# Attention with a gated feed-forward: the maxima's rows copied by VectorE, adjacent queries, context loaded from SyncE, three stacked blocks in DRAM

### What does this kernel compute?

```python
q = split_heads(layernorm(x) @ Wq + bq)          # 16 heads of 32
k = split_heads(ctx @ Wk + bk)
v = split_heads(ctx @ Wv + bv)
scores = einsum('bhqd,bhkd->bhqk', q, k) / sqrt(32)
attn = softmax(where(mask, -1e15, scores))
x = x + tanh(g_xattn) * (einsum('bhqk,bhkd->bhqd', attn, v).merge_heads() @ Wo + bo)
x = x + tanh(g_ffn) * ffn(layernorm(x))          # untouched by the change
```

### Which lines change?

The third block is written to DRAM too (the half that stands twice is stored from one source into two blocks; the other in a second transfer), and each head's stack is read in one transfer for the queries and one for the keys, instead of two each. The stacks become 128 rows high; the last 32 rows of the queries hold the maxima's halves, each repeated 16 times, against 2/32 in the keys' last rows, and VectorE copies them there in four copies a head, in place of two DMAs from SyncE. Tile t holds the adjacent queries t*128 to t*128+127 instead of every fourth. The loads of the context's tiles, the store of the first result tile and the load of x's first tile move from GpSimd's to SyncE's queue.

```diff
-    KS = MROW + 2
+    KS = P
-        nm_rows = sb("nm_rows", [P, TT * HD], F32R)
+        nm_rows = sb("nm_rows", [P, TT * HD])
-        stacks = nc.dram_tensor("a_stacks", (2, 2, 2, P, T), F32, kind="Internal").ap()
+        stacks = nc.dram_tensor("a_stacks", (2, 2, BLK, P, T), F32, kind="Internal").ap()
...
-            22: [("ct", 3, A), ("wo", 2, B, 9, ALL), ("q", 0, C, 0, 2)], 23: [("q", 0, C, 2, 8)],
-            24: [("sums", 1, B), ("ct", 0, A), ("q", 0, C, 8, ALL)], 25: [("wo", 3, B, 0, 9)],
+            22: [("ct", 3, A), ("wo", 2, B, 9, ALL)], 23: [("q", 0, C, 0, 7)],
+            24: [("sums", 1, B), ("ct", 0, A), ("q", 0, C, 7, ALL)], 25: [("wo", 3, B, 0, 9)],
...
+        ON_SP = {7: [("store", 0), ("x", 0), ("ctx", 1)], 8: [("ctx", 2), ("ctx", 3)], 10: [("ctx", 0)]}
...
-            6: [("bias", 1)], 10: [("lower", 3)], 13: [("rstd", 1, TT)], 16: [("store", 0)], 17: [("x", 0), ("ctx", 1)],
-            18: [("ctx", 2)], 19: [("ctx", 3)], 20: [("store", 1), ("rstd", 0, 1)], 21: [("res", 2)],
-            22: [("bias", 2), ("ctx", 0)], 24: [("store", 2)], 25: [("res", 3)], 26: [("bias", 3)], 28: [("store", 3)],
+            6: [("bias", 1)], 10: [("lower", 3)], 13: [("rstd", 1, TT)], 19: [("rstd", 0, 1)], 20: [("store", 1)], 21: [("res", 2)],
+            22: [("bias", 2)], 24: [("store", 2)], 25: [("res", 3)], 26: [("bias", 3)], 28: [("store", 3)],
...
             def take_to_dram(n, kind, g):
...
-                sp.dma_start(stacks[g % 2, is_k].rearrange("b p t -> p b t"), both[:].bitcast(F32)).then_inc(staged, 16)
+                to = stacks[g % 2, is_k]
+                twice = to[0:BLK:2] if is_k else to[0:2]
+                sp.dma_start(twice.rearrange("b p t -> p b t"),
+                             stage[0].bitcast(F32).unsqueeze(1).to_broadcast([P, 2, T])).then_inc(staged, 16)
+                sp.dma_start(to[1 if is_k else 2], stage[1].bitcast(F32)).then_inc(staged, 16)
             def stack_head(n, h):
...
-                q, k = stacks[g % 2, 0, :, head], stacks[g % 2, 1, :, head]
-                sp.dma_start(q_stack[:2 * HD, j].bitcast(F32), q[0:1].to_broadcast([2, HD, T])).then_inc(stacked[j], 16)
-                sp.dma_start(k_stack[:2 * HD, j].bitcast(F32), k).then_inc(stacked[j], 16)
-                sp.dma_start(q_stack[2 * HD:MROW, j].bitcast(F32), q[1]).then_inc(stacked[j], 16)
-                sp.dma_start(k_stack[2 * HD:MROW, j].bitcast(F32), k[0]).then_inc(stacked[j], 16)
-
-            def maxima_rows(n, h):
-
-                j = h % G
-                wait_apart(sp, nm_turned, n_head(n, h))
-                for half in range(2):
-                    to = q_stack[MROW + half:MROW + half + 1, j].bitcast(F32).rearrange("p (b q) -> p b q", b=G)
-                    sp.dma_start(to, nm_rows[half * (HD // 2)::HD].bitcast(F32)).then_inc(nm_in[j], 16)
+                sp.dma_start(q_stack[:MROW, j].bitcast(F32), stacks[g % 2, 0, :, head]).then_inc(stacked[j], 16)
+                sp.dma_start(k_stack[:MROW, j].bitcast(F32), stacks[g % 2, 1, :, head]).then_inc(stacked[j], 16)
...
             def body(i, prev, cur, nxt):
                 for h in range(H):
...
-                    if cur:
-                        maxima_rows(i, h)
...
+                    for kind, t in ON_SP.get(h, ()):
+                        n = batch_of(kind, 2 * h, i, prev, cur, nxt)
...
+                        if kind == "store":
+                            store(n, t)
+                        elif kind == "ctx":
+                            load_ctx(n, t)
+                        elif cur:
+                            load_x(n, t, prev)
...
             def scores(i, h, pair):
...
-                queries = q_stack[:MROW, j].rearrange("p (c t) -> p t c", t=TT)
...
-                    nc.tensor.matmul(psS[:, qt % 2], queries[:, qt], k_stack[:MROW, j],
+                    nc.tensor.matmul(psS[:, qt % 2], q_stack[:MROW, j, qt * P:(qt + 1) * P], k_stack[:MROW, j],
                                      start=True, stop=True).then_inc(s_full, 1)
...
             def maxima_rows(n, h):                      # on VectorE
...
-                before = (h - 1) % G
-                wait(dve, nm_in[before], 32 * (n_group(n, h // G) - (1 if h % G == 0 else 0)))
-                nc.vector.transpose(nm_rows[:].bitcast(F32).rearrange("p (c r t) -> p t c r", c=2, t=TT),
+                nc.vector.transpose(nm_rows[:].rearrange("p (t c r) -> p t c r", c=2, t=TT),
                                     nm_cols[:].bitcast(F32).unsqueeze(3).to_broadcast([P, TT, 2, HD // 2])).then_inc(nm_turned, 1)
+                wait(dve, nm_turned, n_head(n, h))
+                wait(dve, st_full, n_tile(n, h, TT - 1) - TT * G)
+                for b in range(G):
+                    nc.vector.tensor_copy(q_stack[MROW:, h % G].rearrange("p (t b r) -> p b t r", t=TT, b=G)[:, b],
+                                          nm_rows[b * HD:(b + 1) * HD].rearrange("p (t r) -> p t r", t=TT)).then_inc(nm_in, 1)
```

More of the change, by code:

```diff
@@ L127, in attention_phase @@
         nm_hi, nm_lo, nm_turned = sem("nm_hi"), sem("nm_lo"), sem("nm_turned")
-        nm_in = [sem(f"nm_in{j}") for j in range(G)]
+        nm_in = sem("nm_in")
         staged, bo_full = sem("staged"), sem("bo_full")
@@ L202, in attention_phase @@
             13: [("q", 3, C)], 14: [("norm", 1)], 15: [("norm", 2)], 16: [("k", 3, B), ("norm", 3)], 17: [("xt", 1, C)],
-            18: [("xt", 2, B)], 19: [("xt", 3, C)], 20: [("ct", 1, C)], 21: [("ct", 2, A), ("norm", 0)], 22: [("xt", 0, C)],
+            18: [("xt", 2, B)], 19: [("xt", 3, C)], 20: [("ct", 1, C), ("norm", 0)], 21: [("ct", 2, A)], 22: [("xt", 0, C)],
             23: [("ct", 3, A)], 25: [("ct", 0, A), ("q", 0, C)], 28: [("k", 0, C), ("halve", 0)], 29: [("halve", 1)],
@@ L211, in attention_phase @@
             10: [("k", 2, A), ("stats", 2)], 12: [("stats", 3)], 13: [("q", 3, C)], 15: [("invert", 0, C), ("wo", 0, A)],
-            16: [("k", 3, B)], 17: [("scale", 0), ("xt", 1, C)], 18: [("xt", 2, B)],
-            19: [("xt", 3, C), ("wo", 1, A), ("stats", 0)], 20: [("ct", 1, C)], 21: [("ct", 2, A)], 22: [("xt", 0, C)],
+            16: [("k", 3, B)], 17: [("scale", 0), ("xt", 1, C)], 18: [("xt", 2, B), ("stats", 0)],
+            19: [("xt", 3, C), ("wo", 1, A)], 20: [("ct", 1, C)], 21: [("ct", 2, A)], 22: [("xt", 0, C)],
             23: [("ct", 3, A), ("wo", 2, B)], 24: [("invert", 1, B)], 25: [("ct", 0, A), ("q", 0, C), ("scale", 1)],
@@ L272, in _, with load_weights @@
         def _(sp):
[L273 to L280, removed]
+            def load_weights(k):
+                sp.dma_start(pT[:, k], (Wq, Wk, Wv, Wo)[k].rearrange("(t p) n -> p t n", p=P)).then_inc(w_in[k], 16)
+            sp.dma_start(tile[:, 0], x[0, :P]).then_inc(x_loaded[0], 16)
+            load_weights(0)
+            sp.wait_ge(x_loaded[TT - 3], 16)
+            load_weights(1)
             def take_to_dram(n, kind, g):
@@ L286, in take_to_dram @@
                 for j in range(G):
-                    wait_apart(sp, stacked[j], 64 * (n_group(n, g) - 2))
-                sp.dma_start(stacks[g % 2, is_k].rearrange("b p t -> p b t"), both[:].bitcast(F32)).then_inc(staged, 16)
+                    wait_apart(sp, stacked[j], 32 * (n_group(n, g) - 2))
+                to = stacks[g % 2, is_k]
[3 more added lines that the diff above has]
+                sp.dma_start(to[1 if is_k else 2], stage[1].bitcast(F32)).then_inc(staged, 16)
             def stack_head(n, h):
@@ L293, in stack_head, with store, load_x, load_ctx @@
                 if j == 0:
-                    wait_apart(sp, staged, 16 * n_qk(n, g, 1))
+                    wait_apart(sp, staged, 32 * n_qk(n, g, 1))
                 wait_apart(sp, st_full, n_tile(n, h, TT - 1) - TT * G)
                 head = slice(j * HD, (j + 1) * HD)
-                q, k = stacks[g % 2, 0, :, head], stacks[g % 2, 1, :, head]
-                sp.dma_start(q_stack[:2 * HD, j].bitcast(F32), q[0:1].to_broadcast([2, HD, T])).then_inc(stacked[j], 16)
-                sp.dma_start(k_stack[:2 * HD, j].bitcast(F32), k).then_inc(stacked[j], 16)
-                sp.dma_start(q_stack[2 * HD:MROW, j].bitcast(F32), q[1]).then_inc(stacked[j], 16)
-                sp.dma_start(k_stack[2 * HD:MROW, j].bitcast(F32), k[0]).then_inc(stacked[j], 16)
-            def maxima_rows(n, h):
-                j = h % G
-                wait_apart(sp, nm_turned, n_head(n, h))
-                for half in range(2):
-                    to = q_stack[MROW + half:MROW + half + 1, j].bitcast(F32).rearrange("p (b q) -> p b q", b=G)
-                    sp.dma_start(to, nm_rows[half * (HD // 2)::HD].bitcast(F32)).then_inc(nm_in[j], 16)
+                sp.dma_start(q_stack[:MROW, j].bitcast(F32), stacks[g % 2, 0, :, head]).then_inc(stacked[j], 16)
+                sp.dma_start(k_stack[:MROW, j].bitcast(F32), stacks[g % 2, 1, :, head]).then_inc(stacked[j], 16)
+            def store(n, t):
+                wait_apart(sp, wo_evac, n_tok(n, t))
```

(47 more changed lines are left out.)

### What did one profiled run look like?

How to read it: one execution, slowest core, us unless ns; L and a number is a source line. 1 busy time by engine, 2 the same in 40 slices (tenths; PEclk the granted TensorE clock), 3 DMA queues, 4 the chain that set the end, 5 groups by cost and what they waited for, 6 DMA issues and landing times. The chain is left out here.

```text
span 3118.4 us, 49774 instructions
## 1 busy us (share of the span) xinstructions
PE 2769.1 (89%) x12728; PEld 1965.3 (63%) x12728; DVE 1887.3 (61%) x4122; ACT 1980.3 (64%) x3417; POOL 1440.4 (46%) x1403
## 2 busy tenths in 40 slices
PE   5898988989889898898888989884899999999999
PEld 4555555555555555565555655642688888888887
DVE  3665656566566666665656556552765666666664
ACT  3776766667667676676766767662655656656554
POOL 2566666666666666666566666664111010010110
PEclk7999999999999999999999999986999999999999
DMA  4333333333333333333333333321323323323321
GB/s 144 109 114 115 122 110 120 113 116 125 106 119 116 123 119 106 123 113 131 111 109 118 112 112 126 103 93 61 135 95 128 107 89 134 108 81 135 108 91 72
DMA packets 163705, 348.74 MB, mean 112 GB/s; under 512 B 25984, under 2 KB 28032, under 8 KB 163392
## 3 DMA queue, kind: packets, MB, share of 16 engines
q1 hardware_dynamic: 142544, 279.09, 26.3%
q0 software_dynamic: 20976, 67.92, 6.9%
HBM read 245.21 MB, written 100.66 MB: 111 GB/s over the span
## 5 line engine op out<-in xcount | busy, mean ns | idle before, releaser
L771 DVE CUSTOM_DVE_ANT_0 a_unused<-a_psS,a_maskb 128x512 bf16<-128x512 f32 x1024 | 665.3, 687 | 427.1 <-PE a_psS L481 374.5
L653 ACT ACTIVATE a_pT<-a_psX 128x512 f32<-128x512 f32 x1024 | 556.4, 597 | 381.1 <-PE a_psX L491 373.1
L659 ACT ACTIVATE a_psX<-a_maskT 128x512 f32<-128x512 uint8 x1024 | 576.5, 608 | 0.0
L481 PE MATMUL a_psS<-a_k_stack,a_q_stack 96*128 96x512 f32 x1024 | 404.1, 474 | 182.7 <-DMA a_k_stack<-a_stacks 162.3
L414 POOL TENSOR_TENSOR a_psumP<-a_pT 128x512 f32<-128x512 f32 x256 | 329.4, 1287 | 360.0 <-PE a_lin L529 336.3
L481 PEld LDWEIGHTS a_psS<-a_k_stack,a_q_stack 96*128 96x128 f32 x1024 | 284.9, 316 | 306.5 <-issue 213.9
L491 PE MATMUL a_psX<-a_q_stack,a_k_stack 98*128 98x512 f32 x1024 | 360.8, 425 | 13.5 <-ACT a_psX L659 9.8
L417 POOL TENSOR_TENSOR a_psumP<-a_psumP,a_pT 128x512 f32<-128x512 f32 x256 | 329.3, 1286 | 24.8 <-ACT a_pT L653 13.1
L419 POOL TENSOR_TENSOR a_psumP<-a_psumP,a_pT 128x512 f32<-128x512 f32 x256 | 328.0, 1281 | 20.1
L1037 POOL TENSOR_TENSOR f_vare<-f_mv,f_eps_c 128x4 f32<-128x4 f32 x16 | 9.0, 564 | 616.5 <-DVE f_mv L1242 616.5
L519 PE MATMUL a_psC<-a_pT,a_v 128*32 128x512 f32 x2048 | 260.3, 628 | 3.5 <-ACT a_maskT L689 3.5
(11 more groups left out here) (166 smaller groups left out, 5424.0 us busy)
## 6 DMA issues: line engine op xcount, KB each, us to landing
a_stacks<-a_stage SPq DMA_DIRECT2D x128, 512.0 KB, 5.3
f_raw<-in_L_ffn_W SPq DMA_DIRECT2D x128, 512.0 KB, 5.7
a_q_stack<-a_stacks SPq DMA_DIRECT2D x256, 128.0 KB
a_k_stack<-a_stacks SPq DMA_DIRECT2D x256, 128.0 KB
a_tile<-in_x POOLq DMA_DIRECT2D x80, 256.0 KB, 5.6
a_tile<-in_ctx POOLq DMA_DIRECT2D x64, 256.0 KB, 6.0
a_q_stack<-a_stacks SPq DMA_DIRECT2D x256, 64.0 KB
a_k_stack<-a_stacks SPq DMA_DIRECT2D x256, 64.0 KB
```

Of the source, the lines that this page charges most:

```text
L481: nc.tensor.matmul(psS[:, qt % 2], queries[:, qt], k_stack[:MROW, j], start=True, stop=True).then_inc(s_full, 1)
L653: nc.scalar.activation(pT[:, j, kt], psX[:, kt % 2], ACT.Exp).then_inc(exp_done, 1)
L659: nc.scalar.activation(psX[:, kt % 2], maskT[:, kt], ACT.Copy, scale=MASKED).then_inc(seeded, 1)
L771: nc.vector.tensor_tensor_reduce(unused[:, qt % 2], psS[:, qt % 2], maskb[:, qt], -1.0, 3e38, ALU.add, ALU.min, nmax[:, qt:qt + 1]).then_i ...
```

### How fast was the old version?

| what | value |
|---|---|
| median of 2 runs | 3113.16 us |
| the profiled execution's own time | 3119.95 us |
| its span in the profile | 3118.4 us |
| attention, first to last turned scores, about | 70 to 2050 us |
| busy in 1500 to 2050 us: PE, DVE, ACT, POOL | 482.15, 332.28, 372.91, 343.12 us of 550.00 |
| DMA share and rate in that stretch | 0.35, 114 GB/s |
| store of a group's two halves (512 KB), issue to landing | 5.3 us median |
| load of a tile of context (256 KB), issue to landing | 6.0 us median |
| feed-forward, 2120 to 3118 us: PE busy | 943.43 of 998.00 us |

### Faster or slower?

New time over old: 1.061, so slower.

The changed kernel takes 3303.73 us (median of 2, 3299.29 to 3308.18) against 3113.16 us before: ratio 1.061, 95% interval 1.057 to 1.065. It is 190.6 us slower. The last turned scores end at about 2304 us of the span instead of 2113, so all of it lies in the attention; the feed-forward is as long as it was. (The 2050 us given above for the end of the attention before is some 60 us early.)

The account below looks back on a forecast made before the run. The prediction took TensorE, busy 438.44 of 500 us, to bound the attention. Its terms, 90 + 30 - 15 - 25 = 80 us less, gave 3033 us, range 2955 to 3110.

Parts of the forecast that it names:

- TensorE sets the pace: Attention: TensorE, busy 438.44 of 500 us, bounds it; only its idle eighth, about 245 of 1980 us, can be won.
- Four copies at 0.2 us: VectorE's maxima copies in attention: 205 us in all fits its idle 39%, but delays some maxima, 15 us back.
- 1 us from each of 128 stack waits: Scores waiting for a head's stack: two loads issued in about 1.1 us land it about 1 us sooner, 90 us won.
- 30 of 56 us of waits for context: Turns waiting for context tiles: loads no longer stand behind GpSimd's adds, 30 of 56.0 us won.
- Larger stores: Stage's stores grow from 512 to 768 KB; ScalarE waits about 1 us longer each time, more often: 25 us back.
- The strongest way to the other side: Attention: late stores hold ScalarE, copies delay maxima; the 120 gain is eaten, about 60 us added, 3170 us; slower given 0.09.
- the two parts that promised 95 us of gain: Stack loads and stores with three blocks (90 us won, 25 back), and context loads moved to SyncE (30 won).

### Why was the prediction wrong?

The prediction was 3033 us, 80 us faster, with a range of 2955 to 3110; the changed kernel took 3303.73 against 3113.16 us, 190.6 us slower, far outside. The step that failed is the price of VectorE's four copies a head, put at 15 us of the kernel's time.

**The main cause is the form of VectorE's copies.** Four copies a head move the maxima's halves into the stack, 128 float32 to a partition, SBUF to SBUF. A copy that overlaps nothing on GpSimd takes 0.22 us, but the mean of all 1024 is 0.645: when GpSimd is in an add of 128x512 (1.28 us, three a head for the sums over the keys), the copy waits inside the instruction until that add ends. All 444 copies of more than 0.324 us end within 0.10 us after such an add. In one place of the trace four copies take 4.73 us beside four adds back to back, and TensorE then idles 4.02 us for the maximum behind them. VectorE reads the maxima from two banks of scores, so TensorE waits for a bank: its own wait for the maxima before the scores rose from 18 to 279 us. With each copy made by a maximum over an axis of length 1, same engine, place and shapes, each took 0.278 to 0.286 us and the kernel 3135.07 us, which gives back 169 of the 191 us. With the maxima's rows written by DMA again, and tiles of every fourth query as before, it took 3134.57 us. With the copies left as they are and GpSimd's adds cut to 32 columns, the copies took 0.258 us on the mean and the kernel 3118.1 us, 186 us less, where the same cut in the kernel before won only 24.5.

The Trainium skill, SBUF — State Buffer, section Who interferes with whom, describes a lock: where a copy or cast of VectorE runs in a 2-port mode, whichever of it and a GpSimd instruction is issued first holds the shared ports for the whole instruction, and the other waits. The trace agrees on VectorE's side, with copies of up to 1.845 us beside GpSimd's work; the trace names no mode, and GpSimd's adds were no longer with a copy beside them (1.278 us) than without (1.285). By the same section of the Trainium skill, a `tensor_reduce` on this chip never contends. The trace agrees: the reduction took at most 0.286 us beside the same adds.

The kernel before shows the signs. GpSimd was busy 317 of 500 us, and a subtraction of 128x4 on VectorE, also from SBUF to SBUF, has a median of 0.202 us, a longest of 3.3 and this mean (ns, behind the busy time):

```profile
L777 DVE TENSOR_TENSOR a_nm_cols<-a_nmax,a_nm_cols 128x4 fp32r<-128x4 f32 x256 | 122.8, 480 | 169.4 <-ACT a_nm_cols L664 169.3
```

Step by step:

- *TensorE sets the pace, and only its idle eighth, some 245 us, can be won.* True of the kernel before, but it stopped being so: VectorE went from 61 to 84% busy between 1000 and 1500 us and became what scores wait for, and TensorE fell from 88 to 83%.
- *Four copies at 0.2 us, 0.8 us a head, 205 us in all, which fit into VectorE's idle time: 15 us back.* This is the step that failed. The length of a free copy was nearly right (0.224 median), the term was not: 660 us in all, of which 660.3 - 1024 x 0.224 = 431 us were waits for GpSimd, and a form without them gave the kernel 169 us back, where 15 were counted as the whole cost. The prediction took a length without asking what runs beside it.
- *1 us from each of 128 stack waits, 90 us.* Not there. With three blocks and two loads alone the stack waits fell only from 146.8 to 130.8 us, and the kernel took 3114.13 us, 1.0008 of before, where this term and that of the stores would have made it 65 us faster. Two loads issue in 1.52 us where four took 2.07 and 1.1 was forecast.
- *30 of 56 us of waits for context.* They went wholly, but with context from SyncE alone scores waited 201.2 us for their stacks instead of 146.8, and the kernel took 3117.95 us, 1.0018 of before. There SyncE waits up to 3.0 us, 14 times, for the store of the first result tile, with stack loads behind it. That this is what lengthened the stack waits is likely, but not shown.
- *Larger stores, 25 us back through ScalarE.* ScalarE's wait for the stage rose from 66.5 to 95.8 us with three blocks alone. As a wait, that is the right direction and about the right size; what it costs in the kernel's time no run separates.
- *The strongest way to the other side* named larger stores and the copies in the chain from scores to maxima, and put 3170 us on both, about 57 us slower than before. It had the right place on the path, but not the wait for GpSimd; the loss was over three times as large.

What stays open: without the waiting copies the change is still 24 us slower than before (ratio 1.0091, or 1.0088 with the rows by DMA), while its two DMA parts alone cost 2.6 and 6.5 us. That they hinder one another on SyncE's queue is possible, but was not tested; in the trace with both, and the rows by DMA, scores wait 163.3 us for their stacks, less than the 201.2 with context from SyncE alone. Adjacent queries made the weight loads of the scores 0.187 us instead of 0.309 (medians, with the reduction and before), and no run shows them to move the time.

### What carries over to other kernels?

Before moving work to VectorE, look at what GpSimd does in the same stretch and at the spread, not the median alone, of VectorE's short SBUF-to-SBUF operations: here a mean far above the median (0.645 against 0.224 us) was a wait inside the instruction, and the list of waits did not show it. If a copy must run beside long GpSimd operations, try a form that doesn't wait, even if it is a little longer by itself (0.28 against 0.22 us here won 169 us). When a transfer moves to another engine's queue, count its waits there as well, since what stands behind it is held up: here the two parts that promised 95 us of gain between them gave none.

### What did the runs show of the hardware?

- A float32 copy from SBUF to SBUF on VectorE, 32 partitions by 128, took 0.22 us free. The 411 copies that began while a GpSimd add was running took 0.83 to 1.34 us. The longest, 1.85 us, lay over one of GpSimd's own DMA issues (0.62) and the add behind it (1.28). A reduction over an axis of length 1 with the same operands took 0.278 to 0.286 us throughout, and the 128x128 transpose before it 0.31.
- The subtraction of 128x4 with both inputs in SBUF waits in the same way: in the kernel with the reduction one took 1.32 us beside GpSimd's adds while the next took 0.17; with small adds in the kernel before its mean fell from 0.480 to 0.208 us.
- The transpose that writes the maxima's rows took 0.408 us when it wrote with a stride of four numbers and 0.311 us when it wrote adjacent ones. The score matmul's weight load went from 0.309 us (every fourth column) to 0.187.
- GpSimd's adds did not get longer beside the copies: the first of a head's three took 1.282 us after and 1.287 before.
